# Retention attention and sparse MLP: the state product and update ahead of the intra-chunk product

## The diff under test

The second gate half and the transposes of the next step's input now stand ahead of the scores. Then come the state product, which now opens the accumulation of the output, the state update, and last the intra-chunk product, which closes it. The waits stand with the products that need them: the one for masked scores is now in front of the intra-chunk product alone, and `o_ps` is signalled behind it. Only TensorE's order changes.

```diff
@@ -1252,6 +1252,10 @@
                         ins.then_inc(qkT_ps, 1)
                 project(4, G0, 1024, 0, first).then_inc(g_ps, 1)
 
+                project(5, G0, 1024, 512, first).then_inc(g_ps, 1)
+                if not last:
+                    hT_turn(t + 1)
+
                 pe.wait_ge(kT_ok, t + 1)
                 pe.wait_ge(qT_ok, t + 1)
                 for j in range(H):
@@ -1259,31 +1263,27 @@
                     ins = pe.matmul(ps[:, j % 2, (j // 2) * P:(j // 2) * P + P], kT[rows, j // 2], qT[rows, j // 2],
                                     start=True, stop=True)
                 ins.then_inc(s_ps, 1)
-                project(5, G0, 1024, 512, first).then_inc(g_ps, 1)
-                if not last:
-                    hT_turn(t + 1)
-
-                pe.wait_ge(s_ok, t + 1)
+
                 pe.wait_ge(v_ok, t + 1)
+                o = [ps[:, 2 + j % 2, (j // 2) * DV:(j // 2) * DV + DV] for j in range(H)]
                 if cross:
                     pe.wait_ge(state_ok, t + 1 if update else STEPS - B + 1)
-                o = [ps[:, 2 + j % 2, (j // 2) * DV:(j // 2) * DV + DV] for j in range(H)]
-                for j in range(H):
-                    ins = pe.matmul(o[j], sc[:, slot(j)], v[:, j], start=j < 2, stop=not cross, skip_group_check=True)
-                if cross:
                     for j in range(H):
                         rows = slice(64 * (j % 2), 64 * (j % 2) + 64)
-                        ins = pe.matmul(o[j], qT[rows, j // 2], state[rows, b, (j // 2) * DV:(j // 2) * DV + DV],
-                                        start=False, stop=True, skip_group_check=True)
+                        pe.matmul(o[j], qT[rows, j // 2], state[rows, b, (j // 2) * DV:(j // 2) * DV + DV],
+                                  start=j < 2, stop=False, skip_group_check=True)
+                if update:
+                    if not first:
+                        pe.wait_ge(x2_ok, t)
+                    for j in range(H):
+                        ins = pe.matmul(ps[64 * (j % 2):64 * (j % 2) + 64, 6, (j // 2) * DV:(j // 2) * DV + DV],
+                                        qk[:, H + j], v[:, j], start=True, stop=True)
+                    ins.then_inc(u_ps, 1)
+                pe.wait_ge(s_ok, t + 1)
+                for j in range(H):
+                    ins = pe.matmul(o[j], sc[:, slot(j)], v[:, j], start=j < 2 and not cross, stop=True,
+                                    skip_group_check=True)
                 ins.then_inc(o_ps, 1)
-                if not update:
-                    return
-                if not first:
-                    pe.wait_ge(x2_ok, t)
-                for j in range(H):
-                    ins = pe.matmul(ps[64 * (j % 2):64 * (j % 2) + 64, 6, (j // 2) * DV:(j // 2) * DV + DV],
-                                    qk[:, H + j], v[:, j], start=True, stop=True)
-                ins.then_inc(u_ps, 1)
 
             pe.wait_ge(consts_in, 32)
             hT_turn(0)
```

## The computation

```python
def body(S, inp):
    qb, kb, vb = inp
    attn = jnp.einsum('bhid,bhjd->bhij', qb, kb) * Dmask
    o_intra = jnp.einsum('bhij,bhje->bhie', attn, vb)
    o_cross = jnp.einsum('bhid,bhde->bhie', qb * cross_decay[None, :, :, None], S)
    S = chunk_decay[None, :, None, None] * S + jnp.einsum('bhid,bhie->bhde', kb * k_decay[None, :, :, None], vb)
    return (S, o_intra + o_cross)
...
o = rmsnorm(o, gnorm_w) * (g * jax.nn.sigmoid(g))
h = o.reshape(B, T, N_HEADS * DV) @ o_w
```

## Baseline

| | before |
|---|---|
| time, median of 3 runs | 2619.18 us (2618.16 to 2619.81) |
| time of the profiled execution | 2618.81 us |
| its span | 2617.0 us |
| granted TensorE clock, mean | 0.999 |
| TensorE products busy | 2589.6 us, 99% |
| VectorE busy | 1548.5 us, 59% |
| ScalarE busy | 772.5 us, 30% |
| GpSimd busy | 852.0 us, 33% |

### Its profile

One profiled execution on the slowest core, in us unless ns is written; L12 is line 12 of the kernel. 1 busy time (PEld: TensorE's weight loads), 2 busy tenths in 40 slices (PEclk: granted clock), 3 DMA queues, 4 the chain that ended last, 5 costly groups with the idle time before them and its releaser, 6 DMA issues. The chain is left out here.

```text
span 2617.0 us, 33713 instructions
## 1 busy us (share of the span) xinstructions
PE 2589.6 (99%) x13016; PEld 2147.8 (82%) x13016; DVE 1548.5 (59%) x2277; ACT 772.5 (30%) x1167; POOL 852.0 (33%) x886
## 2 busy tenths in 40 slices
PE   7999999999999999999999999999999999999999
PEld 6888888888888888888888888888888888888887
DVE  6554445544555564545544555586777677676667
ACT  4333333333333231222312313222322332232222
POOL 1344434444444313314234233222232322222223
PEclk9999999999999999999999999999999999999999
DMA  5133333445445446576676676655565566545654
GB/s 167 65 122 124 124 136 112 126 119 138 122 115 130 121 153 249 205 249 245 223 260 228 225 267 211 234 212 209 217 243 196 202 224 230 211 171 221 232 198 137
DMA packets 248395, 482.60 MB, mean 184 GB/s; under 512 B 131152, under 2 KB 150736, under 8 KB 234448
## 3 DMA queue, kind: packets, MB, share of 16 engines
q1 hardware_dynamic: 248272, 480.98, 53.1%
HBM read 392.05 MB, written 88.87 MB: 184 GB/s over the span
## 5 line engine op out<-in xcount | busy, mean ns | idle before, releaser
L401 PE MATMUL ps<-XCh,WU 128*128 128x512 f32 x1512 | 588.7, 389 | 4.3 <-DMA WU<-wu_dram 1.7
L403 PE MATMUL ps<-XCh,WU 128*128 128x512 f32 x1512 | 588.2, 389 | 0.0
L402 PE MATMUL ps<-XCl,WU 128*128 128x512 f32 x1512 | 588.2, 389 | 0.0
L673 POOL TENSOR_TENSOR hh<-C 128x512 f32<-128x512 f32 x108 | 150.7, 1396 | 834.0 <-ACT C L840 834.0
L664 POOL TENSOR_TENSOR UTl<-hh,UTh 128x512 fp32r<-128x512 f32 x216 | 279.1, 1314 | 333.0 <-ACT UTh L811 333.0
L401 PE MATMUL ps<-WD,UTh 128*128 128x512 f32 x864 | 338.5, 392 | 4.6 <-DVE res L1095 2.7
L401 PEld LDWEIGHTS ps<-XCh,WU 128*128 128x128 f32 x1512 | 283.8, 188 | 65.1 <-DVE p L1169 2.7
L403 PE MATMUL ps<-WD,UTl 128*128 128x512 f32 x864 | 337.0, 390 | 0.0
L402 PE MATMUL ps<-WD,UTh 128*128 128x512 f32 x864 | 337.0, 390 | 0.0
L403 PEld LDWEIGHTS ps<-XCh,WU 128*128 128x128 f32 x1512 | 283.8, 188 | 59.1
L402 PEld LDWEIGHTS ps<-XCl,WU 128*128 128x128 f32 x1512 | 283.8, 188 | 58.6
(11 more groups left out here) (121 smaller groups left out, 3762.3 us busy)
## 6 DMA issues: line engine op xcount, KB each, us to landing
WU<-wu_dram SPq DMA_DIRECT2D x108, 1792.0 KB, 7.3
WD<-wd_dram SPq DMA_DIRECT2D x216, 512.0 KB, 4.9
xt<-L_attn_hidden_states SPq DMA_DIRECT2D x32, 256.0 KB, 2.7
x_dram<-rc SPq DMA_DIRECT2D x32, 256.0 KB, 2.0
wu_dram<-stage SPq DMA_DIRECT2D x64, 128.0 KB, 2.2
wu_dram<-bl SPq DMA_DIRECT2D x64, 128.0 KB, 2.1
stage<-x_dram SPq DMA_DIRECT2D x8, 1024.0 KB, 7.2
res<-x_dram SPq DMA_DIRECT2D x8, 1024.0 KB, 7.7
```

The costliest lines, as they stand in the source:

```text
L401: pe.matmul(dst, lh, rh, start=start, stop=False, skip_group_check=True)
L402: pe.matmul(dst, lh, rl, start=False, stop=False, skip_group_check=True)
L403: return pe.matmul(dst, ll, rh, start=False, stop=stop, skip_group_check=True)
L673: pool.tensor_tensor(hh[:, s % 2, u, 1], C21[:], C22[:], ALU.mult).then_inc(hh2_ok, 1)
```

## Expected

TensorE was taken to bound the attention loop, so the change could only remove changes of shape and add waits. +18 +3 -5.5 gave about +16 us, 2635 us, range 2626 to 2643 us.

## Timing with the edit

| | before | after |
|---|---|---|
| median of 6 runs, alternating | 2618.67 us (2617.31 to 2623.22) | 2629.27 us (2628.51 to 2630.85) |
| span of the profiled execution | 2617.0 us | 2629.1 us |

What follows compares the result with a forecast made beforehand.

Steps and rivals of the forecast that it cites:

- new waits on the scaled output: Before the output's transposes: about 0.65 us of wait in each of 28 steps with a state update, some 18 us.
- waits on the masked scores: First four and last four steps, masking covered by only one product group: some 0.35 us each, 3 us in all.
- saved in changes of shape: Second gate half directly behind the first: 0.15 to 0.2 us saved a step, 5 to 6 us over 32 steps.
- the spare time: From the output's last scaling (574.27) to the transposes' first weight load (574.66): 0.39 us to spare in the kernel before.
- The waits that the kernel before already had: 2.0 us in 5 steps, 0.4 us each, in the trace before; said to fit the last four steps without update.
- the same cover as before: Last four steps, without state update: the output's cover was taken to stay as in the kernel before.
- The way to the other side: VectorE's chain behind the output shortens by itself, only saved changes of shape stay: 2613 us; faster was given 0.05.

Runs made afterwards that it cites:

- products' order alone: The changed kernel with the second gate half and the input transposes put back behind the scores: 2639.95 us, ratio 1.0074 to the kernel before.

## Review

### Why the prediction was right, and which term was off

The forecast was 2635 us, slower, from 18 us of new waits on the scaled output, 3 us of waits on the masked scores and 5.5 us saved in changes of shape. The kernel took 2629.27 us against 2618.67 us, 10.6 us more: right in direction and cause, and 6 us too high.

**The main cause.** Before, the output of a step was complete while the state update still ran; in the changed kernel it is complete at the step's end, 1.18 us later against the start of the next step. The work that scales it, on ScalarE, VectorE and GpSimd, takes 5.86 us in both kernels. TensorE needs the result behind the query and key projections of the next step; from the start of these to the start of the output's transposes it now takes 6.19 us, against 5.58 us: 0.61 us lost a step, and another 0.07 us in the transposes themselves (0.86 us from start to start, against 0.79 where they do not wait). With the order of the products changed and the gate half left where it was, the kernel was 20.2 us slower and this wait was the only new one of TensorE's products; with the update put back behind the output and all else as in the changed kernel, the wait of the transposes' weight load fell from 26.3 us in 30 steps to 1.8 us in 3, though a wait on the masked scores took its place and that kernel was 11.0 us slower than the kernel before; with VectorE's additions to the state moved out of the chain, each steady step got 0.32 us shorter and the kernel came to 2622.48 us, while the same move on the kernel before changed nothing (2619.35 against 2619.74 us).

**The size of that wait** was forecast at about 0.65 us and came to 0.68, but partly by luck, since its parts were off to both sides. The output is complete 1.18 us later against the step's end (its square began 0.90 us ahead of the next step and begins 0.28 us behind its start), not 1.05. On the other side, the spare time had been read from the weight load of the transposes, at 574.66 us, while the product behind it began only at 574.89: those 0.23 us of lead could be given up before a product came late. The load is late by about 0.84 us (0.05 of it from the end of the scaling to the load), the product by 0.61. So 0.13 us of the later completion, 0.05 us behind the scaling and the 0.07 us in the transposes had been left out, and the 0.23 us of lead made up for most of it.

**The waits that the kernel before already had** were taken as a confirmation: 2.0 us in 5 steps, 0.4 us each, put down to the last four steps, where no update stands behind the output. Only three of them stand there, at 868.47, 897.10 and 925.74 us; the other two, at 104.48 and 133.10 us, stand near the start, where VectorE had waited 0.32 us for GpSimd's scale. And where no update stands between the output and the next step, the forecast's own sum asks for 0.65 us, not 0.4. The waits are shorter because these steps have no additions to the state: in the first of them the square starts at 862.87 and the scaling ends at 868.41, 5.54 us instead of 5.86:

```profile
862.87 1.03 ACT L772 ACTIVATE rs<-ps 128x1024 f32<-128x1024 f32 x1 [2.25 <-PE ps L1276]
...
867.19 1.22 DVE L1034 TENSOR_TENSOR sc<-sc,ors 128x1024 f32<-128x1024 f32 x1 [0.91 <-POOL ors L600]
```

So the kernel before already showed the 0.32 us a step that the changed kernel gave back when the additions were moved.

**The masked scores** were forecast to wait only in the first four and last four steps. That is so: from the second step on 7 waits of up to 0.4 us on the product, 2.6 us together. From start to start they cost a little more, as the group ahead of the wait takes 1.40 instead of 1.02 us in the first four steps and 1.49 instead of 0.99 in the last four: 3.5 us in all, with 3 forecast. The last four do not have quite the same cover as before, as was assumed: the transposes of the output start 5.88 us behind the query and key projections there, not 5.71, since the intra-chunk product runs on behind the start of the next group for longer than the state product did (0.24 us against 0.07). With all savings counted, the last four intervals grew by 0.6 us in all. In steady steps the mask was ready some 0.6 us early. That these waits are not the main cause is shown by the kernel with the gate half left in its place: it has none of them and is slower still, 2639.95 us.

**The term that was mis-sized is what is saved.** The forecast gave 0.15 to 0.2 us a step for one change of shape fewer. Measured, moving the gate half and the input transposes ahead of the scores is worth 0.43 us a step (30.18 us without it, 29.75 with it). The two gate halves in one piece take 5.54 us instead of 5.77, 0.23 us, near the 0.2 foreseen. But the scores now stand directly ahead of the state product, and each of the two, of 64 rows, is 0.10 us shorter for it (0.99 instead of 1.09 us). The new order of the three products costs next to nothing in shapes (+0.03 us with the input transposes: they take 0.09 us more, the intra-chunk product 0.07 less). The balance of a steady step is -0.43 + 0.03 + 0.68 = +0.28 us, where the steps show +0.30, and the forecast had assumed about +0.45 to +0.5. Over the 28 steps that have a state product, the missed 0.23 to 0.28 us are 6.4 to 7.8 us, more than the 6 us between forecast and result. The rest was made up by small terms that the forecast had too low: by the same rows about 1 us each for the order (0.03 us a step) and for the main wait, and 0.5 us each for the masked scores and for the later output of the last four steps.

**The way to the other side**, that VectorE's chain would shorten by itself because the update lies ready, did not happen: the additions to the state had not waited for the update before either (the update ended at 569.38, the first addition began at 571.73, right behind the product of output and gate), and the chain stayed at 5.86 us. What shortened it was to move the additions behind the scaling.

Not separated: between the scalings of the first step and the second the time grew by 1.4 us, between the starts of their scores by only 0.4. Weights are still being prepared there, and no run set that apart.

### What to carry to other kernels

Where an engine is full, a reordering of its work is to be priced by two lists: for each result, how much work stands between its completion and its next use, against the length of the chain between them; and for each seam, where one group of products follows another, what the shapes on its two sides are. Before such work moves, look whether the chain holds something that its consumer does not need: here two additions of 1.3 us stood in it, free in one order and costing 0.3 us a step in the other. And a wait that is already in the trace is to be held against the forecast's own sum, not only against its cause: the 0.4 us found where 0.65 was due pointed to those additions.

### What the runs showed of the hardware

A product's time depends on its neighbour. A group of 64 rows, sixteen entries in the trace, takes 1.09 us from its start to that of the next group where its neighbours have 128 rows, and 0.99 us where scores and state product stand together. The weight loads show a part of it: in the kernel before, the first load of the state product starts with its product, both at 567.20; behind the scores it starts at 571.51, 0.11 us ahead of its product at 571.62. The Trainium skill, TensorE: Matmul & The Clock Gate, section "Step-by-step: what each phase is for", says that TensorE pulls a weight load ahead of running products where the row groups do not conflict or the load goes to the background buffer. The start times here fit that, but no run separated it from other costs of the seam.

A wait on TensorE can cost more than its gap. The transposes of the output take 0.86 instead of 0.79 us where they wait, with the same neighbours; without the wait their first weight load starts 0.23 us ahead of the first product (574.66 and 574.89), with it both start together (581.64). The intra-chunk product takes 1.98 us behind a wait, with load and product both at 574.94, against 1.88 before, with the load 0.11 us ahead (565.21 and 565.32), but its neighbours differ there. Where its load has no lead in either case, the wait adds nothing: in the last four steps it takes 1.81 us behind a wait of 0.43 us (from 870.65, changed kernel) and 1.81 us without one (from 880.54, products' order alone). So what is lost besides the gap goes with the lead of the weight load; no run set the two apart.
